# Separate buffers for the last chunk of a fused vision transformer layer, and its output product between the halves of the down product

**Profile.** The page is one execution under the profiler, slowest core; times in us unless marked ns, Lnnn a source line. Parts: engine busy times, 40 slices in busy tenths (PEclk is TensorE's granted clock), DMA queues, the critical chain, the costliest instruction groups (busy, mean ns, idle before and its releaser), DMA issues.

```text
span 1724.1 us, 47459 instructions
## 1 busy us (share of the span) xinstructions
PE 1568.0 (91%) x15168; PEld 1421.5 (82%) x15168; DVE 1454.2 (84%) x3114; ACT 1037.8 (60%) x2171; POOL 681.4 (40%) x725
## 2 busy tenths in 40 slices
PE   6657999999999999999999999999999999999774
PEld 6646888888888888888988888888988888888764
DVE  4556899899898998998989988998899889999833
ACT  0234676667666766666666766676667666766441
POOL 2233543444334534444345444543454444432220
PEclk9878999999999999999999999999999999999986
DMA  5234455544444555444445555444445454444311
GB/s 212 85 110 126 128 154 155 159 137 133 134 132 129 151 155 158 140 137 133 137 122 151 155 154 150 134 128 144 123 142 154 152 155 133 129 120 126 111 31 37
DMA packets 128020, 231.02 MB, mean 134 GB/s; under 512 B 31905, under 2 KB 110339, under 8 KB 116867
## 3 DMA queue, kind: packets, MB, share of 16 engines
q1 hardware_dynamic: 127974, 230.42, 44.2%
HBM read 150.42 MB, written 65.07 MB: 125 GB/s over the span
## 4 chain that ended last, share of the span: by engine, by line
PE 50%; DVE 19%; issue 15%; POOL 4%; ACT 4%; DMA 3%; DVEq 1%; SPq 1%; ACTq 0%; POOLq 0%
PE dense L772 9%; PE dense L556 8%; PE score L602 3%; DVE g_hi L1214 3%; PE near L602 3%; DVE g_lo L1217 3%; PE score L653 3%; PE value_bank L722 2%; PE far L653 2%; PE score L619 2%; PE dense L741 2%; DMA g<-shares 2%; PE far L741 2%; DVE qk L1169 2%; POOL e_near L1352 2%
## 5 line engine op out<-in xcount | busy, mean ns | idle before, releaser
L1346 POOL TENSOR_SCALAR_AFFINE_SELECT e_far<-e_far 128x512 f32<-128x512 f32 x256 | 199.3, 778 | 366.3 <-ACT e_far L956 365.3
L1331 POOL TENSOR_TENSOR x_lo<-x_raw,x_hi 128x1176 fp32r<-128x1176 f32 x62 | 165.9, 2698 | 203.2 <-ACT x_hi L887 203.2
L1324 POOL TENSOR_TENSOR rstd<-shifted,minus_half 98x4 f32<-98x4 f32 x64 | 75.0, 1172 | 394.4 <-DVE shifted L1084 394.4
L956 ACT ACTIVATE e_far<-far 128x392 f32<-128x392 f32 x352 | 165.9, 499 | 86.6 <-PE far L686 86.4
L1132 DVE TENSOR_REDUCE negmax<-score 116x2 f32<-116x392 f32 (+1 forms) x384 | 188.8, 524 | 20.8 <-PE score L653 10.9
L772 PE MATMUL dense<-g_hi,sign 128*128 128x392 f32 x512 | 194.5, 380 | 0.2
L1132 DVE TENSOR_REDUCE negmax<-far 116x2 f32<-116x392 f32 (+1 forms) x384 | 187.5, 527 | 5.5 <-PE far L648 5.3
L1352 POOL TENSOR_SCALAR_AFFINE_SELECT e_near<-e_near 68x272 f32<-68x272 f32 x256 | 188.3, 736 | 0.0
L772 PE MATMUL dense<-g_lo,sign 128*128 128x392 f32 x512 | 174.5, 341 | 0.0
L556 PE MATMUL dense<-x_hi,tok_hi 128*128 128x392 f32 x384 | 137.2, 357 | 9.7 <-PEq L101 9.7
L1217 DVE TENSOR_TENSOR g_lo<-g,g_hi 128x392 fp32r<-128x392 f32 x256 | 132.3, 556 | 0.0
(11 more groups left out here) (190 smaller groups left out, 5021.2 us busy)
## 6 DMA issues: line engine op xcount, KB each, us to landing
x_raw<-x_in SPq DMA_DIRECT2D x32, 1176.0 KB, 6.2
parts_kept<-part SPq DMA_DIRECT2D x192, 196.0 KB, 2.4
q_stack<-parts_kept SPq DMA_DIRECT2D x192, 196.0 KB
k_stack<-parts_kept SPq DMA_DIRECT2D x192, 196.0 KB
h_kept<-h_new SPq DMA_DIRECT2D x32, 392.0 KB
g<-o_sums SPq DMA_DIRECT2D x256, 49.0 KB, 2.2
g<-shares SPq DMA_DIRECT2D x128, 98.0 KB
h_now<-h_kept SPq DMA_DIRECT2D x32, 392.0 KB
```

Source lines behind the costliest of these rows:

```text
L956: act.activation(e_far[:, i % E_SLOTS, 2 * pair:2 * pair + 2, :].rearrange("k h q -> k (h q)"), far_banks[(2 * i + pair) % 3][:, 0:2 * T], ...
L1331: pool.tensor_tensor(x_lo[:, at, :], x_raw[:, at, :], seen(x_hi[:, at, :]), ALU.subtract).then_inc(x_lo_done.sem, 1)
L1346: pool.affine_select(out=tile, in_=tile, compare_op=ALU.is_ge, fill=0.0, base=0, pattern=[[0, 4], [1, P]], channel_multiplier=-1).then_inc ...
```

**Timings so far.**

| | before |
|---|---|
| median of three runs | 1729.32 us |
| profiled execution, time / span | 1725.83 us / 1724.1 us |
| TensorE matmul busy | 1568.0 us (91%) |
| VectorE busy | 1454.2 us (84%) |
| ScalarE busy | 1037.8 us (60%) |
| granted TensorE clock, mean | 0.973 |
| granted clock, 1672 to 1684 us | 0.88 |
| granted clock, 1684 to 1700 us | 0.61 |
| granted clock, 1700 to 1712 us | 0.65 |
| TensorE busy in 1684 to 1700 us | 4.75 of 16.00 us |
| sums of the last attention complete | 1656.87 us |

**Task.**

```python
h = _L0_tok_ref(x, L0_tok_W)                                  # patches (768) @ W -> 256
h = h + _L0_attn_ref(_layernorm(h), Wq_down, ..., Wv_up, Wc)
#   att = softmax(causal(q @ k.T / sqrt(16))); y = att @ v; returns y @ Wc
h = h + _L0_ffn_ref(_layernorm(h), w1, b1, w2, b2)
#   gelu(x @ binarize(w1).T + b1) @ binarize(w2).T + b2        # 256 -> 1024 -> 256
```

**Modification.** For chunk 31 alone (`final`), `y` and `den` lie in `qk`, the residual sum in `h_now` in place of `h1`, and the normalised rows in `xn0` in place of `xn1`; its output product goes to two other PSUM banks. TensorE does that product after the first 8 of the 16 units of the down product of chunk 30, and no longer behind its transposes. VectorE takes the last reciprocal in `body(31)` ahead of the splits of the GELUs, divides behind them, and adds the result of chunk 30 (`finish`) after it has normalised and split chunk 31. The queue of SyncE loads `h` of chunk 31 and half of its y ahead of the store of the reciprocals, the other half between that store and the spread.

```diff
+def final(chunk):
+    return isinstance(chunk, int) and chunk == CHUNKS - 1
...
+    def xn_of(b):
+        return xn[0] if final(b) else xn[1]
...
-    den, y = g[:, 0:KD, :], g[:, KD:2 * KD, :]
+    def den_of(c):
+        return (qk if final(c) else g)[:, 0:KD, :]
+    def y_of(c):
+        return (qk if final(c) else g)[:, KD:2 * KD, :]
+    def h1_of(b):
+        return h_now if final(b) else h1
...
+    def out_of(b):
+        return [score[1], near] if final(b) else out_banks
...
-        def load_y(c):
+        def load_sums(c):
...
+        def load_y(c, odd):
+            hi_split = known(sp, g_hi_done.all(c - 1)) if there(c - 1) else 0
+            lo_split = known(sp, g_lo_done.all(c - 1)) if there(c - 1) else 0
             sp.wait_ge(const_done.sem, CONSTS)
-            if there(c - 1):
+            if there(c - 1) and not final(c):
                 sp.wait_ge(g_hi_done.sem, hi_split)
                 sp.wait_ge(g_lo_done.sem, lo_split)
...
         def body(c, attend=True, front=True, tok=True, prefetch=True, ffn=True, late=True):
-            if ffn:
+            if ffn and not final(c - 1):
+                store_shares(c - 1)
                 spread_shares(c - 1)
...
-            if ffn:
+            if ffn and not final(c - 1):
                 load_h(c - 1)
...
+            if final(c):
+                load_h(c)
             if attend:
-                load_y(c)
+                load_sums(c)
+                load_y(c, 0)
+            if final(c):
+                store_shares(c)
+            if attend:
+                load_y(c, 1)
+            if final(c):
+                spread_shares(c)
...
         def project_out(b, u, attend, front):
-            if u == 0 and there(b - 1):
+            if u == 0 and there(b - 1) and not final(b):
                 pe.wait_ge(out_ready.sem, out_ready.all(b - 1))
...
         def ffn_up(b, m, tok):
+            if m == 2 and final(b):
+                pe.wait_ge(out_ready.sem, out_ready.all(b - 1))
...
                 for unit in range(16):
                     ffn_down(c - 2, unit)
+                    if final(b) and unit == KH - 1:
+                        project_out(b, 0, attend, front)
+                        project_out(b, 1, attend, front)
...
-            if ffn and not attend:
-                project_out(b, 0, attend, front)
-                project_out(b, 1, attend, front)
...
         def normalise(n):
             dve.wait_ge(rstd_done[1].sem, rstd_done[1].all(n))
-            if there(n - 1):
+            if final(n):
+                dve.wait_ge(turn_done[0].sem, turn_done[0].all(n))
+            elif there(n - 1):
...
         def residual(b):
             dve.wait_ge(h_loaded.sem, h_loaded.all(b))
-            if there(b - 1):
+            if there(b - 1) and not final(b):
                 dve.wait_ge(out_stored.sem, out_stored.all(b - 1))
...
                 split_guard(c)
-            elif ffn:
-                invert(b)
-            if late:
+            if late and not final(b):
                 finish(c - 2)
-            if ffn:
+            if ffn and not final(b):
                 divide(b)
...
             if ffn:
                 split_turned(1, b)
+            if final(b):
+                finish(c - 2)
+            if final(c):
+                invert(c)
...
                 for pair in range(2, KH, 2):
                     split_g(b, pair)
+            if final(c):
+                divide(c)
```

More of the change, by code:

```diff
@@ L388, in load_guard @@
                 sp.dma_start(q_stack[ROWS + r:ROWS + r + 1, :, :], guard[:, r, :]).then_inc(guard_loaded.sem, 16)
-        def load_y(c):
-            hi_split = known(sp, g_hi_done.all(c - 1)) if there(c - 1) else 0
-            lo_split = known(sp, g_lo_done.all(c - 1)) if there(c - 1) else 0
+        def load_sums(c):
             inverted = known(sp, shares_out.all(c - 1)) if there(c - 1) else 0
@@ L403, in load_y, with store_shares @@
                 sp.dma_start(sums[32 * j:32 * j + 32, :], o_sums[32 * j + DH:32 * j + DH + 1, :, :]).then_inc(sums_loaded.sem, 16)
+        def load_y(c, odd):
+            hi_split = known(sp, g_hi_done.all(c - 1)) if there(c - 1) else 0
+            lo_split = known(sp, g_lo_done.all(c - 1)) if there(c - 1) else 0
             sp.wait_ge(const_done.sem, CONSTS)
-            if there(c - 1):
+            if there(c - 1) and not final(c):
                 sp.wait_ge(g_hi_done.sem, hi_split)
                 sp.wait_ge(g_lo_done.sem, lo_split)
[L409 to L414, removed]
+            for j in range(4):
+                rows = slice(odd * 64 + j * DH, odd * 64 + (j + 1) * DH)
+                sp.dma_start(y_of(c)[rows, :, :], o_sums[32 * j:32 * j + DH, odd:QUADS:2, :]).then_inc(y_loaded.sem, 16)
+        def store_shares(c):
             ready = known(sp, recip_done.all(c))
@@ L422, in spread_shares @@
             sp.dma_start(w["shares"][:, :], sums[:, :]).then_inc(shares_out.sem, 16)
+        def spread_shares(c):
             there_now = known(sp, shares_out.all(c))
@@ L428, in spread_shares @@
                 k, odd = divmod(quad, 2)
-                sp.dma_start(den[odd * 64:(odd + 1) * 64, k, :],
+                sp.dma_start(den_of(c)[odd * 64:(odd + 1) * 64, k, :],
                              of[:, quad * N:(quad + 1) * N].unsqueeze(1).to_broadcast([4, DH, N])).then_inc(den_loaded.sem, 16)
@@ L493, in store @@
             sp.wait_ge(out_ready.sem, value)
-            sp.dma_start(dst.rearrange("t p d -> p t d"), h1[:, :, :]).then_inc(out_stored.sem, 16)
+            sp.dma_start(dst.rearrange("t p d -> p t d"), h1_of(b)[:, :, :]).then_inc(out_stored.sem, 16)
         def body(c, attend=True, front=True, tok=True, prefetch=True, ffn=True, late=True):
-            if ffn:
+            if ffn and not final(c - 1):
+                store_shares(c - 1)
                 spread_shares(c - 1)
@@ L577, in turn_ffn @@
                 for t in range(TILES):
-                    mm = pe.transpose(turn_banks[1][k][:, t * Q:(t + 1) * Q], xn[1][:, t, k * P:(k + 1) * P], w["ident"][0:Q, 0:Q])
+                    mm = pe.transpose(turn_banks[1][k][:, t * Q:(t + 1) * Q], xn_of(b)[:, t, k * P:(k + 1) * P], w["ident"][0:Q, 0:Q])
                 mm.then_inc(turn_done[1].sem, 1)
@@ L740, in project_out @@
                 for i, (k, a, v) in enumerate(steps):
-                    mm = pe.matmul(out_banks[u][0:Q, (t % 2) * D:(t % 2 + 1) * D], a[:, k, t * Q:(t + 1) * Q], v[:, k, :],
+                    mm = pe.matmul(out_of(b)[u][0:Q, (t % 2) * D:(t % 2 + 1) * D], a[:, k, t * Q:(t + 1) * Q], v[:, k, :],
                                    start=(i == 0), stop=(i == len(steps) - 1))
@@ L1092, in normalise @@
             for t in range(TILES):
-                ins = dve.tensor_scalar(xn[1][:, t, :], h1[:, t, :], moments[1][:, t, 0:1], rstd[1][:, t:t + 1],
+                ins = dve.tensor_scalar(xn_of(n)[:, t, :], h1_of(n)[:, t, :], moments[1][:, t, 0:1], rstd[1][:, t:t + 1],
                                         ALU.subtract, ALU.mult)
@@ L1116, in residual @@
                 at = slice(2 * u, 2 * u + 2)
-                dve.tensor_tensor(h1[:, at, :].rearrange("q t d -> q (t d)"), out_banks[u][0:Q, 0:2 * D],
+                dve.tensor_tensor(h1_of(b)[:, at, :].rearrange("q t d -> q (t d)"), out_of(b)[u][0:Q, 0:2 * D],
                                   h_now[:, at, :].rearrange("q t d -> q (t d)"), ALU.add).then_inc(h1_ready.sem, 1)
@@ L1199, in divide @@
             dve.wait_ge(den_loaded.sem, den_loaded.all(c))
+            y, den = y_of(c), den_of(c)
             dve.tensor_tensor(y[:, :, :], y[:, :, :], den[:, :, :], ALU.mult).then_inc(y_done.sem, 1)
@@ L1222, in finish @@
                 at = slice(2 * u, 2 * u + 2)
-                dve.tensor_tensor(h1[:, at, :].rearrange("q t d -> q (t d)"), dense[u][0:Q, 0:2 * D],
-                                  h1[:, at, :].rearrange("q t d -> q (t d)"), ALU.add).then_inc(out_ready.sem, 1)
+                dve.tensor_tensor(h1_of(b)[:, at, :].rearrange("q t d -> q (t d)"), dense[u][0:Q, 0:2 * D],
+                                  h1_of(b)[:, at, :].rearrange("q t d -> q (t d)"), ALU.add).then_inc(out_ready.sem, 1)
         def body(c, attend=True, front=True, tok=True, prefetch=True, ffn=True, late=True):
@@ L1253, in body @@
                 residual(b)
-                stats_of(1, h1, range(TILES))
+                stats_of(1, h1_of(b), range(TILES))
                 moments_of(1, b)
```

**Effect.** New time over old: 0.9876, so faster.

The changed kernel takes 1710.98 us (median of four runs, 1707.87 to 1712.33) against 1731.53 us of the kernel before (1728.31 to 1735.17) in the same comparison. The ratio is 0.9876 with a 95% interval of 0.9856 to 0.9897: a gain of about 21 us, between 18 and 25.

The account below looks back on a forecast made before the run. TensorE (91% busy) sets the pace away from the tail; after the last attention one chain sets the end. 1729.3 less 15 for the earlier last FFN and 0.5 for the clock gives 1713.8 us, range 1709.5 to 1718.5.

Parts of the forecast that it names:

- The early copies and the denominators: Last chunk's tail: y copies at about 1659.4 to 1662.2, denominators there at 1672 to 1674.4, y split at about 1676.
- The product between the halves: TensorE, last output product: reached at 1673.9, idles 2 to 3 us, runs 3 us at full clock or 4.7 at low.
- The turn: Start of the last chunk's FFN: begins at 1685 to 1688 instead of 1700.91, 13 to 16 us gained.
- late end: Last FFN starts at 1688, after the other down product half (2.9 to 5.2 us), eviction and transposes (1.6 to 2.0).
- early end: Last FFN starts at 1685, when normalised rows arrive, 5.4 us after the output product ends at 1679.5.
- The clock of the last FFN: Last FFN on TensorE: a shorter pause ahead of it may spare up to 2 us of low clock; counted as 0.5.
- The slower case: Loop: reordered queue program costs 0.7 us in each of 28 chunks, 20 us, giving 1734 us; held unlikely, slower 0.02.

**Why the prediction was right, and where its sizes were off.**

The main cause of the outcome is the one forecast: the last chunk's copies to y no longer wait for the splits of the GELU results of the chunk before. The tail, from the complete sums of the last attention to the end, fell by 19.34 us. With y and the denominators put back into the buffer of those results and all else kept, 14.97 of the 19.34 us were lost again; with the early y alone, 13.02 us were gained.

The forecast of 1713.8 us lay 2.8 us above the measured 1710.98, inside the range of 1709.5 to 1718.5. This is closer than the forecast of the gain: 15.5 us against 20.55 between the medians and 19.34 in the tail. That the times lie closer is luck with the starting point: I took 1729.32 us from three runs, and the four of the comparison have 1731.53, 2.2 us more. Of the tail's 3.84 us that the forecast lacked, 2.1 are the clock of the last FFN and 1.7 the chain up to it.

- **The early copies and the denominators.** I forecast y split 19.1 us after the sums of the last attention, with the denominators landing about when VectorE is done with the previous splits. It was 18.9 us (1679.20 less 1660.31), and VectorE divided without a pause. On the way two deviations offset each other. I added the store's 1.8 us and the second four y copies' 2.8 us one behind the other, which with the other terms ends the issue at 1669.7 us, where I wrote 1669; in the run the copies were issued 0.41 us after the store began, and the queue was through 11.1 us after the sums instead of 12.1 to 12.8. The previous splits ended about 0.4 us later than I had them.
- **The product between the halves.** I forecast a pause of 2 to 3 us ahead of it and a product of 3 us at the full or 4.7 at the low clock. The pause was 1.60 us, the granted clock in the 12.6 us around it 1.00, and the product took 2.9 us. With y shared again the pause was 14.53 us, and the product's matmuls showed 0.42 us instead of 0.28.
- **The turn,** the first transpose of the last chunk's normalised rows, with which its FFN starts. I forecast it 13 to 16 us earlier and counted 15; it was 16.7 us (44.04 less 27.31 us after the sums), more than the best case. The late end let the other half of the down product, 2.9 to 5.2 us, set it; at the full clock that half was done in time, and the normalised rows came last, as in my early end, as the 0.51 us pause for VectorE shows. They came 0.8 us ahead of that end: the product was done 22.1 us after the sums instead of 22.6, and the rows followed in 5.2 us instead of 5.4.
- **The clock of the last FFN.** This is the term that was mis-sized: "up to 2 us", counted as 0.5, it measured 2.6 us (23.19 less 20.58 us from turn to end). I had seen that the pause would be shorter but gave that little weight. With the product moved back alone, the pause was 5.22 us and the rest took 23.66 us; with extra matmuls of no use in that pause, the turn stayed at 30.02 us after the sums and the rest took 20.53. In every kernel run here a pause of about 0.5 us ahead of the turn gave 20.5 to 20.6 us behind it, and pauses of 5.2 to 9.9 us gave 22.7 to 23.8, not in the order of their length. The Trainium skill, TensorE: Matmul & The Clock Gate, section on the HAM clock gate, says that the array is throttled by default and activity releases it. The two runs with and without extra matmuls agree, at a mean granted clock of 1.00 and 0.54 in the 9 us behind the turn.
- **The buffers of residual and normalised rows.** I gave them no term of their own. With the product behind the transposes they made no difference that stands out of the spread (0.5 us), but the product between the halves needs them: with these shared again the tail was 60.83 us instead of 47.89, since the residual waited for chunk 30's result to be added and stored (issued at 1691.12, residual at 1694.25).
- **The slower case,** 0.7 us more in each chunk of the loop through the reordered queue program, did not come. The two profiled executions differ by 3.44 us ahead of the tail, but the one before is its kernel's fastest. An estimate for the others: the medians before, 1731.5 and 1733.8 us in the two comparisons, less the tail of 67.2 and the 1.7 us between time and span put the last sums at about 1662.6 and 1664.8 us. The six profiles of kernels with the new queue program have them at 1659.94 to 1664.95, so no slowing of 20 us is in the loop.

The tail's 19.34 us and the 20.55 us between the medians agree within the interval of 18 to 25 us.

**What to carry to other kernels.**

In a software pipeline the last chunk has no neighbour to hide its waits, while buffers of the stages that have ended lie idle. Look there for a buffer that only the last chunk shares, and for an in-order queue on which its wait holds back transfers that are ready: here one buffer, with the order of copies and divisions that it allows, gave 13 of 19 us. When TensorE is to pause on a chain, move its independent work into the pause that stands ahead of its longest stage: half of the down product and its transposes, moved into a pause of 5.2 us, gave 2.7 us of chain and 3.1 us of clock. Give such moved work buffers of its own, or what follows it waits for what it was moved ahead of (a tail of 60.83 instead of 47.89 us).

**What the runs showed of the hardware.**

- A pause of 5.2 us in TensorE's work cost 3.1 us afterwards, and the clock stayed low well into the next busy stretch: with the product moved back the turn began at 1691.84 us and the matmuls still took 0.53 us each at 1699.66, 7.8 us later. Before the change the output product, after a pause of 12.37 us, started at 1690.95 and reached its fast spacing at about 1694.8, in 3.9 us. The pauses differ and so does the work; what sets the time of recovery was not tried.
- With the whole change, pauses of 1.60, 0.77, 0.51 and 1.41 us within 12 us, with work between them, left the clock at 1.00.
- The denominators were slow to land. In the three kernels where the division waited for them it began 4.5 us (y shared), 5.4 us (before) and 5.8 us (product moved back) after the last of their four issues had left the queue, while a y copy of half the size landed 2.2 us after its issue in the median. The trace shows where this time goes. With y shared, while nothing else was moving on the core (columns as in the stretches above):

```profile
1684.50:1689.00 4.50, 0.00 (x0) 0.00 (x0) 0.00 (x0) 0.00 (x0) 0.00 (x0) 0.50 0.24 84
1689.00:1689.70 0.70, 0.00 (x0) 0.00 (x0) 0.02 (x1) 0.00 (x0) 0.00 (x0) 0.50 0.02 9
```

The DMA engines were busy for a quarter of their time at 84 GB/s for 4.5 us, and the division began at 1689.68, right behind. With the whole change `h` of chunk 31, as large as the four transfers together (392 KB), moved in about 2 us, from 1660 to 1662, at 204 GB/s and a share of 0.72. So the wait is transfer at a low rate more than a fixed delay. Whether denominators that are spread in another way would land sooner was not tried; in the whole change VectorE was ready for them only about 1 us after they had stopped moving.
